# Two evictions and the way back of a turned group, moved within the steps of ScalarE and VectorE

## What was changed

The first half of the second LoRA factor is evicted at step 56 (`LORA_B_AT`), at the end of the step in which it is gated, where it was evicted in step 57; the second half takes the first half's old place in step 57. At the end of each step the way back (`back_in_hi`, `back_in_lo`) now comes ahead of the next turn (`turned_hi`; `turn`) on both engines, and VectorE's `turn_back` ahead of `turn`.

```diff
--- before.py
+++ after.py
@@ -693,8 +693,10 @@
 
             def second_layer_last(v):
 
-                if v == LORA_B_AT + 1:
-                    lora_b_hi(1)
+                if v == LORA_B_AT:
+                    lora_b_hi(0)
+                if at_step(v, BACK_AT, NQ):
+                    back_in_hi(v - BACK_AT)
                 if at_step(v, SPLIT_AT, NQ):
                     turned_hi(v - SPLIT_AT)
                 if v in KERNEL_AT:
@@ -707,8 +709,6 @@
                     act.wait_ge(shared_in, 32)
                     act.activation(br[64:96, 0, :, :, :].rearrange("p t c m -> p t (c m)"),
                                    shb_f.unsqueeze(1).to_broadcast([R, TB, H]), ACT.Copy).then_inc(sh_hi, 1)
-                if at_step(v, BACK_AT, NQ):
-                    back_in_hi(v - BACK_AT)
 
 
             for (kind, *at), _ in ring[:place["gate", 0, 0]]:
@@ -749,7 +749,7 @@
                 if 1 <= u < CTX_AT:
                     silu(u - 1)
                 if u == LORA_B_AT + 1:
-                    lora_b_hi(0)
+                    lora_b_hi(1)
                 if u < UNITS:
                     first_group(u, 1)
                 if LAG <= u < UNITS + LAG:
@@ -1008,24 +1008,24 @@
                 if at_step(v, LORA_A_AT + 1, PH):
                     lora_a_lo(v - LORA_A_AT - 1)
                 if v == LORA_B_AT + 1:
-                    lora_b_lo(0)
+                    lora_b_lo(1)
                 if ax_step(v - 1) is not None:
                     lora_down_lo(ax_step(v - 1))
 
             def second_layer_last(v):
 
-                if v == LORA_B_AT + 1:
-                    lora_b_lo(1)
+                if v == LORA_B_AT:
+                    lora_b_lo(0)
+                if at_step(v, BACK_AT, NQ):
+                    back_in_lo(v - BACK_AT)
+                if at_step(v, CTX_AT, NQ):
+                    turn_back(v - CTX_AT)
                 if at_step(v, TURN_AT, NQ):
                     turn(v - TURN_AT)
-                if at_step(v, CTX_AT, NQ):
-                    turn_back(v - CTX_AT)
                 if at_step(v, SHARED_AT, TB):
                     shared_b_lo(v - SHARED_AT)
                 if at_step(v, LIN_AT, TB * C):
                     finish(*divmod(v - LIN_AT, C))
-                if at_step(v, BACK_AT, NQ):
-                    back_in_lo(v - BACK_AT)
 
 
             dve.wait_ge(zeros_in, 16)
```

## The program it belongs to

```python
# layer 0: attention-mixed channels, then a dequantized gated FFN
mixed = einsum('boi,bih->boh', agg_w(cond), x) + agg_b(cond)[:, :, None]
x = x + (silu(mixed @ gate) * (mixed @ up)) @ down          # 512 -> 1792 -> 512
# layer 1: grouped convolution plus context, then linear plus LoRA
y = conv1d(x, weight, pad=4, groups=4) + (cond @ c_weight.T)[:, :, None] + fside[None, :, None]
A_eff = einsum('bn,nri->bri', gate, lora_A)                 # 8 groups, rank 32
B_eff = einsum('bn,nor->bor', gate, lora_B)
delta = B_eff(A_eff y) + lora_B_shared (lora_A_shared y)
x = x + y @ kernel + bias + delta
```

## The kernel as it stood

| | before |
|---|---|
| median of 3 runs | 485.89 us (485.8 to 486.44) |
| profiled execution, its time / its span | 485.5 us / 483.7 us |
| TensorE matmul busy | 463.0 us, 96% of the span |
| VectorE / ScalarE / GpSimd busy | 390.6 (81%) / 284.3 (59%) / 337.7 (70%) |
| mean granted TensorE clock | 0.992 |

### Profiler output for the unedited kernel

How to read it: one execution, slowest core, us unless ns; L and a number is a source line. 1 busy time by engine, 2 the same in 40 slices (tenths; PEclk the granted TensorE clock), 3 DMA queues, 4 the chain that set the end, 5 groups by cost and what they waited for, 6 DMA issues and landing times.

```text
span 483.7 us, 6752 instructions
## 1 busy us (share of the span) xinstructions
PE 463.0 (96%) x2037; PEld 372.3 (77%) x2037; DVE 390.6 (81%) x598; ACT 284.3 (59%) x529; POOL 337.7 (70%) x276
## 2 busy tenths in 40 slices
PE   5999999999999999999999999999999769999997
PEld 3878788878887888887788888788785548787875
DVE  3699999989999799999988999989986555544431
ACT  5476686656657766566766666575573664343310
POOL 2549989869999878999978899989887532111000
PEclk9999999999999999999999999999999889999999
DMA  8473544250000002000001300001000001111112
GB/s 320 149 239 115 212 132 141 121 191 1 1 1 1 1 1 89 0 1 1 0 3 47 112 0 1 1 1 51 37 2 0 27 1 45 43 45 44 45 43 87
DMA packets 11316, 28.45 MB, mean 59 GB/s; under 512 B 1264, under 2 KB 1776, under 8 KB 10000
## 3 DMA queue, kind: packets, MB, share of 16 engines
q1 hardware_dynamic: 11136, 27.76, 16.1%
q10 hardware_dynamic: 144, 0.26, 0.1%
HBM read 23.82 MB, written 4.19 MB: 58 GB/s over the span
## 4 chain that ended last, share of the span: by engine, by line
PE 77%; POOL 9%; issue 9%; ACT 2%; DVE 1%; DMA 1%; ACTq 0%; POOLq 0%
PE psum L428 32%; PE psum L440 16%; PE psum L501 8%; PE psum L452 7%; POOL acc L804 4%; PE psum L413 3%; PE psum L489 3%; PE psum L509 2%; POOL resid L822 2%; PE psum L401 2%; POOL hid L810 2%; PE psum L474 1%; PE psum L417 1%; PE psum L398 1%; ACT acc L583 1%
## 5 line engine op out<-in xcount | busy, mean ns | idle before, releaser
L428 PE MATMUL psum<-mixed,wgu 128*128 128x512 f32 x896 | 245.2, 391 | 0.1
L912 DVE SCALAR_TENSOR_TENSOR acc<-psum,kc,acc 128x512 f32<-128x512 f32 x336 | 235.2, 746 | 9.1 <-PE psum L428 8.5
L428 PEld LDWEIGHTS psum<-mixed,wgu 128*128 128x128 f32 x896 | 167.3, 188 | 37.2 <-DVE wgu L966 0.9
L822 POOL TENSOR_TENSOR resid<-resid,part 128x512 f32<-128x512 f32 x112 | 145.1, 1295 | 8.9 <-ACT part L603 6.1
L440 PE MATMUL psum<-hid,wd 128*128 128x512 f32 x448 | 139.4, 394 | 6.4 <-DVE wd L974 3.2
L591 ACT ACTIVATE acc<-psum,kc 128x512 f32<-128x512 f32 x112 | 76.3, 685 | 68.9 <-PE psum L428 55.9
L440 PEld LDWEIGHTS psum<-hid,wd 128*128 128x128 f32 x448 | 83.3, 188 | 28.2 <-DVE acc L912 5.2
L804 POOL TENSOR_TENSOR acc<-acc 128x512 f32<-128x512 f32 x56 | 74.3, 1326 | 38.3 <-ACT acc L583 36.8
L923 DVE SCALAR_TENSOR_TENSOR resid<-psum,kc,resid 128x512 f32<-128x512 f32 x112 | 83.3, 745 | 3.8 <-PE psum L440 3.7
L603 ACT ACTIVATE part<-psum,kc 128x512 f32<-128x512 f32 x112 | 76.4, 682 | 4.3 <-PE psum L440 4.3
L810 POOL TENSOR_TENSOR hid<-acc,hid 128x512 fp32r<-128x512 f32 x56 | 72.5, 1296 | 0.7 <-ACT hid L596 0.7
(11 more groups left out here) (103 smaller groups left out, 327.2 us busy)
## 6 DMA issues: line engine op xcount, KB each, us to landing
load<-codes SPq DMA_DIRECT2D x22, 256.0 KB, 3.1
resid<-codes SPq DMA_DIRECT2D x20, 256.0 KB, 3.7
load<-x_rows SPq DMA_DIRECT2D x4, 1024.0 KB, 6.4
resid<-x_phase SPq DMA_DIRECT2D x4, 1024.0 KB, 5.0
out<-part SPq DMA_DIRECT2D x16, 256.0 KB, 2.0
load<-lora_a SPq DMA_DIRECT2D x1, 1024.0 KB, 4.6
load<-k_raw SPq DMA_DIRECT2D x4, 256.0 KB, 5.6
load<-lora_b SPq DMA_DIRECT2D x1, 1024.0 KB, 4.8
```

The source lines that it names most:

```text
L428: last = pe.matmul(t, wgu_v[:, it, kind, g, :], mixed_v[:, tb % 2, half, g, :], start=(half == 0), stop=(half == 1))
L822: pool.tensor_tensor(r, r, part[:, n % 3, :].rearrange("p (b o) -> p b o", b=BB), ALU.add).then_inc(added, 1)
L912: dve.scalar_tensor_tensor(a, bank(name, u, g), sgu[:, u % IT, kind, g:g + 1], a, ALU.mult, ALU.add).then_inc(freed["dve"], 1)
```

## Measured

Run time went down by 1.6%.

With the change the kernel takes 478.18 us (median of 4 runs, 477.96 to 478.67); before it took 485.85 us beside it (485.44 to 486.44). The ratio is 0.9843, 95% interval 0.9826 to 0.986, so 7.7 us less. Measured a second time, the two stood at 478.44 and 485.52 us, ratio 0.9854 (0.9833 to 0.9874), 7.1 us less.

A forecast was written before the change was run, and what follows sets the result against it. TensorE was taken to bound the kernel almost everywhere except the layers' join; 7.1 us idle plus 2.9 of slow matmuls made 10.0 at stake, less 3 remaining gave 7.0 or a little more: 478.6 us, between 476.3 and 481.6.

The forecast's parts named there:

- the first stop: Before the first layer's last down projection: 3.25 us waiting for the LoRA factor's bank, evicted a step late; the wait goes.
- The second stop: Before the first LoRA product: 3.88 us waiting for the fourth group's way back, queued on ScalarE; shrinks by several us.
- What remains: Ahead of the sixth convolution: some 2 us of TensorE waiting for the next group's later turn, about 1 us of lowered clock.
- the 10.0 us that the forecast put at stake: At the join of the two layers: 7.1 us of TensorE idle time and 2.9 us of slow matmuls.
- The other side: Later turn delays GpSimd's last hidden product, then some ten convolutions by 0.63 us each; join waits move; 492 us; slower 0.05.

## Afterwards

### Why the prediction was right

The kernel gained 7.1 to 7.7 us (485.5 to 485.9 us before, 478.2 to 478.4 after); 7.3 us were forecast, to 478.6 us.

**Main cause.** At the join of the two layers TensorE, the engine that bounds the kernel, stood still twice, 3.25 and 3.88 us, and ran the matmuls behind each stop at a lowered clock. The change removes both stops: idle time there falls from 7.13 to 2.94 us, and the matmuls run at full clock, the first LoRA product in 2.98 us instead of 4.51 (5.41 in a second trace). From the first gate product on the traces are 6.4 to 7.8 us shorter, and the two parts of the change each account for one stop: with the factor's eviction moved alone the first stop goes and the kernel takes 483.0 us, with the new order alone the second goes and it takes 482.4 us, beside 486.1.

**The first stop was a wait for a bank: right.** The last down projection claimed the PSUM bank of the first LoRA factor tile, which VectorE still held; with the eviction in the step before, that wait is gone. The 0.28 us that stand at its place are another one, for GpSimd's low half of the last hidden product.

**The second stop was a queue: right, but on VectorE as much as on ScalarE.** The forecast named ScalarE's queue only, with the turn, the kernel split and the shared factor ahead of the way back. With the eviction moved and the new order on ScalarE alone the stop stayed at 3.6 us (483.8 us in all), since VectorE first made a turn that waited for GpSimd; with it on VectorE alone the stop stayed at 3.9 us (482.7), since ScalarE's half came late. The way back crosses both engines, and only the order on both takes the stop away.

**What remains: right in sum, wrong in its parts, and that is luck.** The forecast left 2 us of waiting before the sixth convolution and 1 us of lowered clock, 3.0 in all. The convolution waits 1.50 us and the clock stays at 1.00. That wait was put down to a turn that stands behind the way back and behind the second half's eviction; the way back is not needed for it, since with the eviction moved alone, and the turn still ahead of the way back, it was 1.71 us. Not foreseen were the 0.28 us, and 1.16 us inside the first linear tile: ScalarE's half of the LoRA product is done at 389.05, but VectorE is then busy with a turn and the shared factor and begins its half at 390.93, where before the change it began as soon as ScalarE's was done. The chain of waits after (start, length, what), back from that tile:

```profile
387.90 1.20 POOL wgu L827
...
389.23 0.71 DVE load L946
...
389.97 0.82 DVE wd L981
...
390.93 0.41 DVE hid L990
...
391.78 0.70 DVE hid L990
...
392.52 0.96 PE psum L509 x3
```

GpSimd's half of a turn, VectorE's next turn and the shared factor's low half stand in line ahead of the three operations (L990) that the tile waits for. With the new order alone, without the eviction, the same wait was 1.14 us. Together 2.94 us of idle time are left where 3.0 us were forecast; terms that were too high and missed ones cancel.

Nor do the idle rows hold the whole price of these waits. From 377.10 to 392.52 us TensorE does three convolutions, the LoRA product and twelve matmuls of the linear tile in 15.42 us. Where nothing waits, a convolution takes 2.10 and each of the others 2.73 us in the trace before, 11.76 in all, so 3.66 us are lost, of which the rows show 1.50 + 1.16 = 2.66 as idle. On the other side, the 10.0 us that the forecast put at stake left out the last down projection: behind the first stop its last six matmuls took 2.13 and 2.63 us in the two traces before, where all eight take 2.08 after. So the 7.0 us of the sum (10.0 less 3.0) lie between the 6.4 and 7.8 us that the two pairs of traces show.

**The other side did not come.** The danger named was a later turn that delays GpSimd's last hidden product and then every following convolution, at 492 us. Its first half is real but small, 0.28 us, and a later turn does not make it alone: with the eviction moved and the new order on ScalarE alone, GpSimd's half of that turn waited as long for ScalarE (1.94 us, 1.93 with the whole change) and the down projection did not wait; with the new order on VectorE alone GpSimd's product was as slow (1.74 us) and it did not wait either. Only both together show the wait. Behind the first linear tile TensorE ran without a wait in the traces up to the last LoRA product, as before.

### What to carry to other kernels

A late eviction stops the matmul that comes round to the same bank, not the one that needs the value: count the ring's tiles from the eviction to the next claim. When a handover crosses two in-order engines, move it forward on both or leave it, and look at what then stands ahead of the next handover. A stop of TensorE costs more than its length; the matmuls behind it have to be priced from their own rows, and that part varies from run to run.

### What the runs showed of the hardware

The cost of the clock varies while the stops do not. In two traces of one kernel, both with a 3.88 us stop ahead of it, the first LoRA product took 4.51 us at a mean granted clock of 0.63 and 5.41 us at 0.50, the lower level of 1.2 GHz throughout. With the change a wait of 1.50 us was followed by nine matmuls in 2.39 us at a granted clock of 1.00; with the eviction moved and the new order on ScalarE alone a wait of 2.05 us was followed by nine in 3.16 us at 0.70, at 1.00 in the first microsecond after the wait and at 0.50 in the last.

VectorE and GpSimd slow each other in some operations. VectorE's half of the way back took 0.69 us in the median of the trace after, and 1.67 us where a GpSimd operation was under way, as here after the change:

```profile
371.97 1.35 POOL L827 TENSOR_TENSOR wgu<-load,wgu 128x512 fp32r<-128x512 f32 x1 [1.93 <-ACT wgu L635]
372.20 1.67 DVE L960 TENSOR_TENSOR mixed<-load,mixed 128x512 fp32r<-128x512 f32 x1
...
373.29 1.74 POOL L810 TENSOR_TENSOR hid<-acc,hid 128x512 fp32r<-128x512 f32 x1
```

L960 ends at 373.87, 0.55 us after GpSimd's first operation, and GpSimd's second one takes 1.74 us where the mean of its kind is 1.31; TensorE's 0.28 us of waiting are for that one. The Trainium skill, page "SBUF — State Buffer", section "SBUF: two separate sides", says that a VectorE operation with two SBUF inputs and a GpSimd operation that reads SBUF exclude each other for the whole instruction. The three rows agree with it as far as they go: counted from the end of the operation before, the later two last 0.55 and 1.16 us, no more than they take alone (0.69 and 1.31). The 1.35 us of the first one, whose median is 1.19, are not explained by it.
